# Windowed attention on one core: TensorE's first projection moves ahead of the scores in even steps, and the second ahead of the products with values in step 6

## The chip, the cores and the metric

The program runs on one NeuronCore of one Trainium2 chip. The metric is the device time of the whole program in microseconds (us). Five engines run their own instruction streams and meet at semaphores: TensorE (PE in the rows, with PEld for its weight loads), VectorE (DVE), ScalarE (ACT), GpSimd (POOL) and SyncE (SP, which here issues DMAs).

## What is computed

The reference is a two-layer block. Each layer adds an attention branch and a feed-forward branch to a normalised input. The second "feed-forward" branch is itself a small transformer, and the change is in it alone:

```python
def attn_layer(x, Wqkv, qs, ksc, Wo):
    q, k, v = jnp.split(x @ Wqkv, 3, -1)          # 16 heads of 64
    q = l2norm(q) * qs ; k = l2norm(k) * ksc
    q = q * cos * scale + rotate_half(q) * sin * scale
    k = k * cos / scale + rotate_half(k) * sin / scale
    return local_attention(q, k, v) @ Wo           # window 32, looks at its own and the previous window

for i in range(DEPTH):                             # 6
    x = attn_layer(shift_tokens(x), ...) + x
    x = ffn_layer(shift_tokens(x), ...) + x        # layer norm, gated GELU, two products
```

There are 8 sequences of 512 tokens with 128 channels, so this branch has 6 x 8 = 48 layer-and-sequence pairs.

## The kernel before

`build_local` (L150) does that branch. One **iteration** is one layer of one sequence; there are 48. An iteration has 8 **steps**, n = 0 to 7. The 16 heads are worked in 4 groups of 4 heads. Steps 2g and 2g+1 do the attention of group g: the even step the first half of the tokens, the odd step the second. The work is software-pipelined by hand. In step n TensorE also transposes and multiplies the attention weights of step n-1, makes the values and the transposed queries and keys of the next group, and projects queries and keys for the group after that. Between these stand the output product and the feed-forward branch of the iteration before (`feed`).

The order on each engine is written out in Python, and every wait is on a semaphore count. On TensorE the pieces are these (the loop over n that sets their order is at L526 to L550):

- `scores(n)` (L368): two mask products (L377) and 16 small products of queries and keys (L385, each recorded as two matmuls) into the PSUM tile bS. It waits until the exponentials of step n-1 have left bS (`s_exp`), and in even steps also for the transposed queries and keys of its group (`s_qe`, `s_ke`).
- `project(n, j)` (L421): one product with a 128x512 weight slice into bA or bB (L429, recorded as two matmuls). It waits for the bank to be read out (`s_rot`); in step 4 its first call also waits for the weights (`s_wA`) and for the next sequence's tokens xq (`s_xq`).
- `turn(n-1, t)` (L393): four transposes of the weights Pm into bT (L401). The first waits for `normalise` on VectorE.
- `mix(n-1, t)` (L404): eight products with the values into bO (L417). It waits for ScalarE's copy of bT into PT.
- `values(n, k)` (L432): products for the next group's values into bM (L445). `transpose(n, i)` (L450, odd steps): queries and keys of the next group into bM (L464).
- `feed(n, late)` (L478): among others the output product (L474, steps 0 and 1), a mean (L489) and a variance (L493) in step 2, a broadcast of the reciprocal deviation (L498, end of step 3), and the feed-forward products in steps 4 to 7.

On VectorE a step is `maxima(n)` (L563, reads bS), then in even steps `guess(n)` (L611, starts a square root), two `rotate` and `sums` pairs (L599 to L608), in odd steps two `keys` copies (L627), and `normalise(n)` (L572, the 128x768 product L578). On ScalarE it is `squares` (L738), `turned` (L719, bT to PT), `exps` (L705, in two halves), `values` (L746) or `queries` (L754), and `mixed` (L729). GpSimd does per even step twelve small operations that finish the square root (L141 to L147), two 128x1024 products with it (L823), and a 128x512 addition for every `rotate` (L829). `rotate(n, j)` waits until GpSimd has done the addition of the call two before, since they share a buffer.

SyncE loads xq for the next sequence in step 3, after the last projection of that step (L291, L292). At the five places where the layer changes, the 1 MB of weights Wqk (L276) go out just ahead of it.

Of the kernel before, what the change touches and what calls it, by code (L numbers as in the profile page):

```python
# [149 lines left out]
def build_local(nc, xin, xout, tabs, masks, wqk, wv, wo, w1, w2, scales, small, ident_d,  # L150
# [10 lines left out]
    with ExitStack() as ctx:  # L161
# [77 lines left out]
        def past(eng, s, n):  # L239
            if not isinstance(n, int) or n > 0:  # L240
                eng.wait_ge(s, 1 + n)
# [16 lines left out]
        def turns(n, att, nxt):  # L258
            return att if n < NS - 2 else nxt

        def projects(n, att, nxt):
            return att if n < NS - 4 else nxt
# [99 lines left out]
        def _(pe):  # L362
# [4 lines left out]
            def steps(it, prev, att, nxt, tail=True):  # L367
                def scores(n):  # L368
                    if not att:
                        return  # L370
                    s, par, U = n % 2, n // 2 % 2, 4 * it + n // 2
                    past(pe, s_exp, NS * it + n)
                    if s == 0:
                        past(pe, s_qe, 2 * U + 2)
                        past(pe, s_ke, 2 * U + 2)
                    for r in range(2):
                        mul(bS[:, r * 512:r * 512 + 4 * KB], idb[:], mk[:, 1 if s else 0], start=True, stop=False,  # L377
                            skip_group_check=True)
                    for p in range(2):
                        for t in range(2):  # L380
                            for c in range(2):
                                for r in range(2):
                                    rows, q0 = slice(r * DH, (r + 1) * DH), (2 * s + t) * P + c * QB
                                    o = r * 512 + (2 * p + t) * KB
                                    w = mul(bS[c * QB:(c + 1) * QB, o:o + KB], qT[rows, par, p, q0:q0 + QB],  # L385
                                            kT[rows, par, p, q0:q0 + KB], start=False, stop=True,
                                            tile_position=(r * DH, c * QB), skip_group_check=True)
                    w.then_inc(s_s, 1)

                def done(n):  # L390
                    return att if n >= 0 else prev

                def turn(n, t):  # L393
                    if not done(n):
                        return
                    N = NS * it + n
                    if t == 0:
                        past(pe, s_pn, N + 1)
                    past(pe, s_pte, 2 * N + t)
                    for k in range(HG):  # L400
                        w = nc.tensor.transpose(bT[0:KB, k * P:(k + 1) * P], Pm[:, n % 2, 2 * k + t], idn[:])  # L401
                    w.then_inc(s_pt, 1)

                def mix(n, t):  # L404
                    if not done(n):
                        return
                    N, s, par = NS * it + n, n % 2, n // 2 % 2
                    past(pe, s_pte, 2 * N + t + 1)
                    if t == 0:
                        past(pe, s_ot, N)  # L410
                        if s == 0:
                            past(pe, s_vd, 48 * (4 * it + n // 2 + 1))
                    for p in range(2):
                        for c in range(2):
                            for r in range(2):
                                h, o = 2 * p + r, p * 2 * P + t * P + c * QB
                                w = mul(bO[r * DH:(r + 1) * DH, o:o + QB], Vb[:, par, 4 * s + 2 * t + c, h * DH:(h + 1) * DH],  # L417
                                        PT[:, t, 2 * r + p, c * QB:(c + 1) * QB], start=True, stop=True)
                    w.then_inc(s_pv, 1)

                def project(n, j):  # L421
                    if not projects(n, att, nxt):
                        return
                    u, g = 4 * it + n // 2 + 2, (n // 2 + 2) % GROUPS
                    past(pe, s_rot, 4 * u + j - 1)
                    if n == 4 and j == 0:
                        past(pe, s_wA, ((it + 1) // nb + 1) * 16)
                        past(pe, s_xq, (it + 2) * 32)
                    mul((bA, bB)[j % 2][:], xq[:, j * P:(j + 1) * P], Wqk[:, g * 2 * UW:(g + 1) * 2 * UW],  # L429
                        start=True, stop=True).then_inc(s_qk, 1)  # L430

                def values(n, k):  # L432
                    if not turns(n, att, nxt):
                        return
                    u, g = 4 * it + n // 2 + 1, (n // 2 + 1) % GROUPS
                    if k:
                        past(pe, s_v, 2 * u + 1)
                    else:
                        past(pe, s_ke, 2 * u)
                        if n == 6:  # L440
                            past(pe, s_wV, ((it + 1) // nb + 1) * 16)
                            past(pe, s_xw, (it + 2) * 32)
                    for i in range(2):
                        j = 2 * k + i
                        w = mul(bM[:, i * UW:(i + 1) * UW], xw[:, j * P:(j + 1) * P], Wv[:, g * UW:(g + 1) * UW],  # L445
                                start=True, stop=True)
                    w.then_inc(s_vp, 1)


                def transpose(n, i):  # L450
                    if not turns(n, att, nxt):
                        return
                    u, par, c = 4 * it + n // 2 + 1, (n // 2 + 1) % 2, (0, 2, 1, 3)[i]
                    if i == 0:
                        past(pe, s_v, 2 * u + 2)
                        past(pe, s_kn, 2 * u + 1)
                    if i == 1:
                        past(pe, s_kn, 2 * u + 2)
                    if i in (1, 3):
                        past(pe, s_qe, 2 * u + i // 2 + 1)  # L460
                    if i == 2:
                        past(pe, s_ke, 2 * u + 1)
                    for j in range(T4):
                        w = nc.tensor.transpose(bM[:, j * P:(j + 1) * P], rot[:, par, j, c * P:(c + 1) * P], idn[:])  # L464
                    w.then_inc(s_tp, 1)
# [58 lines left out]
                        w.then_inc(s_w2, 1)  # L524

                for n in range(NS):  # L526
                    scores(n)
                    if n % 2 == 0:
                        project(n, 0)
                        turn(n - 1, 0)  # L530
                        values(n, 0)
                        mix(n - 1, 0)
                        turn(n - 1, 1)
                        project(n, 1)
                        feed(n, False)
                        mix(n - 1, 1)
                        values(n, 1)
                    else:
                        transpose(n, 0)
                        project(n, 2)  # L540
                        turn(n - 1, 0)
                        transpose(n, 1)
                        project(n, 3)
                        mix(n - 1, 0)
                        feed(n, False)
                        transpose(n, 2)
                        turn(n - 1, 1)
                        transpose(n, 3)
                        mix(n - 1, 1)
                    feed(n, True)  # L550

            iterations(pe, steps)

        @block.vector
# [1467 lines left out]
```

## Time and profile before

| what | value |
|---|---|
| median of three runs | 5923.22 us (5916.66 to 5923.33) |
| the profiled execution | 5922.3 us, of which the span is 5920.3 us |
| the local branch (L150) in the trace | about 580 to 4692 us of the span |
| busy share of the span: PE, DVE, ACT, POOL | 85%, 72%, 66%, 53% |
| one iteration between the layer's edges | 83.5 us and 84.0 to 84.6 us in turn |
| granted TensorE clock, 900 to 4500 us | 1.00 |

The span is what the profile covers; the program's time is 2.0 us more in the profiled execution. The branch's iterations repeat closely, so an iteration is read once and multiplied. Iterations come in pairs because the loop of four of the engines holds two of them; the second of a pair ends with the loop's branch.

### The profile page before, as it was taken

How to read it: one execution, taken by the hardware profiler on the slowest of the kernel's cores; microseconds unless marked ns; L12 is line 12 of the kernel's file. 1: busy time of each engine (PE TensorE's matmuls, PEld its weight loads, DVE VectorE, ACT ScalarE, POOL GpSimd, SP SyncE). 2: the span in 40 equal slices, each digit the busy share in tenths (PEclk: the TensorE clock that was granted, in tenths of full speed). 3: DMA queues.
4: the chain of work that ended last, by engine and by line, in shares of the span. 5: the costliest groups of instructions: out<-in, count | busy, mean ns of one | idle time of the engine just before them, and what ended most of it. 6: DMA issues, size and time to landing. Idle time of an engine off the chain costs nothing. (4 is left out here: it accounts for less than half of the span.)

```text
span 5920.3 us, 137436 instructions
## 1 busy us (share of the span) xinstructions
PE 5030.9 (85%) x44320; PEld 3349.6 (57%) x44320; DVE 4286.4 (72%) x8929; ACT 3878.1 (66%) x12978; POOL 3164.2 (53%) x3668
## 2 busy tenths in 40 slices
PE   7997799999999999999999999999999655777765
PEld 5776455555555555555555555555555314666654
DVE  4443788777888777878877888778887336888864
ACT  6663566666666666666666666666666347999960
POOL 0000666656665666566666666566656105898860
PEclk8887899999999999999999999999999767777776
DMA  0000211121112211122111211122111110000002
GB/s 16 14 14 32 65 46 48 48 62 49 48 48 54 57 46 48 46 61 55 48 48 46 64 48 48 47 57 55 48 46 46 39 53 8 0 0 0 0 12 89
DMA packets 215676, 245.78 MB, mean 42 GB/s; under 512 B 18281, under 2 KB 195570, under 8 KB 214002
## 3 DMA queue, kind: packets, MB, share of 16 engines
q1 hardware_dynamic: 215026, 237.48, 14.5%
q8 instruction: 363, 5.95, 0.4%
q14 instruction: 287, 2.35, 0.1%
HBM read 38.22 MB, written 16.78 MB: 9 GB/s over the span
## 5 line engine op out<-in xcount | busy, mean ns | idle before, releaser
L829 POOL TENSOR_TENSOR rot<-mm 128x512 f32<-128x512 f32 x768 | 1081.6, 1418 | 699.5 <-DVE mm L601 699.5
L705 ACT ACTIVATE Pm<-bS,nm 128x96 f32<-128x96 f32 x3072 | 994.9, 340 | 2.4 <-DVE nm L567 1.8
L823 POOL TENSOR_TENSOR rot<-rot,ir 128x1024 f32<-128x1024 f32 x384 | 791.2, 2082 | 19.0 <-POOL ir L147 7.4
L754 ACT ACTIVATE qT<-bM 128x512 f32<-128x512 f32 x384 | 229.3, 597 | 711.0 <-PE bM L464 711.0
L417 PEld LDWEIGHTS bO<-PT,Vb 96*64 96x64 f32 x12288 | 420.4, 137 | 481.9 <-ACT PT L719 344.5
L705 ACT ACTIVATION_READ_ACCUMULATOR Pm<-bS,nm 128x1 f32 x3072 | 635.1, 207 | 0.0
L1117 ACT ACTIVATE n_dA<-ssm_dt,n_A 128x64 f32 (+1 forms) x2048 | 613.6, 374 | 0.2 <-DVE n_A L1223 0.2
L417 PE MATMUL bO<-PT,Vb 96*64 96x64 f32 x12288 | 526.5, 228 | 86.5 <-ACT PT L719 83.3
L738 ACT ACTIVATE sq<-bA 128x512 f32<-128x512 f32 x384 | 228.7, 595 | 559.2 <-PE bA L429 559.2
L464 PE MATMUL bM<-idn,rot 128*128 128x128 f32 x3072 | 491.4, 283 | 115.8 <-ACT qT L754 48.3
L1076 PE MATMUL n_bS<-ssm_bc,n_idn 128*128 (+1 forms) x2112 | 368.4, 348 | 228.8 <-ACT n_Bs L1129 204.1
L578 DVE TENSOR_TENSOR Pm<-Pm,rc 128x768 f32<-128x768 f32 x384 | 546.6, 1423 | 13.1
L141 POOL TENSOR_TENSOR yr<-ir 128x32 f32<-128x32 f32 x576 | 138.3, 240 | 731.3 <-DVE ir L132 701.2
L608 DVE TENSOR_REDUCE ss<-sq 128x8 f32<-128x512 f32 x768 | 518.1, 675 | 0.0
L464 PEld LDWEIGHTS bM<-idn,rot 128*128 128x128 f32 x3072 | 337.9, 141 | 302.0 <-ACT qT L754 96.5
L1076 PEld LDWEIGHTS n_bS<-ssm_bc,n_idn 128*128 128x128 f32 x2112 | 346.9, 255 | 251.2 <-ACT n_Bs L1129 149.3
L401 PE MATMUL bT<-idn,Pm 128*96 128x128 f32 x3072 | 469.4, 275 | 0.4 <-DVE Pm L578 0.3
L401 PEld LDWEIGHTS bT<-idn,Pm 128*96 128x96 f32 x3072 | 343.1, 126 | 220.9 <-issue 200.7
L1185 POOL TENSOR_TENSOR n_dB<-ssm_u,n_Bs 128x2048 f32<-128x2048 f32 x66 | 296.5, 4515 | 316.1 <-ACT n_Bs L1129 246.0
L719 ACT ACTIVATE PT<-bT 96x512 f32<-96x512 f32 x768 | 454.4, 592 | 10.3 <-PE bT L401 10.2
L567 DVE TENSOR_REDUCE nm<-bS 128x8 f32<-128x768 f32 x384 | 364.6, 949 | 124.6 <-PE bS L385 119.9
L429 PE MATMUL bA<-Wqk,xq 128*128 128x512 f32 x768 | 416.6, 624 | 26.3 <-DMA xq<-xT 25.6
(244 smaller groups left out, 11082.5 us busy)
## 6 DMA issues: line engine op xcount, KB each, us to landing
Vb<-Vn SPq DMA_DIRECT2D x192, 384.0 KB, 4.1
Vb<-Vn SPq DMA_DIRECT2D x192, 256.0 KB, 3.9
Vb<-Vn SPq DMA_DIRECT2D x192, 96.0 KB, 3.9
Wqk<-f_wqk SPq DMA_DIRECT2D x6, 1024.0 KB, 5.7
xq<-xT SPq DMA_DIRECT2D x48, 128.0 KB, 2.6
xw<-xT SPq DMA_DIRECT2D x48, 128.0 KB, 3.2
xf<-xT SPq DMA_DIRECT2D x48, 128.0 KB, 2.3
xq<-xT SPq DMA_DIRECT2D x48, 127.8 KB, 2.7
```

The source lines that it names most:

```text
L401: w = nc.tensor.transpose(bT[0:KB, k * P:(k + 1) * P], Pm[:, n % 2, 2 * k + t], idn[:])
L417: w = mul(bO[r * DH:(r + 1) * DH, o:o + QB], Vb[:, par, 4 * s + 2 * t + c, h * DH:(h + 1) * DH], PT[:, t, 2 * r + p, c * QB:(c + 1) * QB], ...
L429: mul((bA, bB)[j % 2][:], xq[:, j * P:(j + 1) * P], Wqk[:, g * 2 * UW:(g + 1) * 2 * UW], start=True, stop=True).then_inc(s_qk, 1)
L464: w = nc.tensor.transpose(bM[:, j * P:(j + 1) * P], rot[:, par, j, c * P:(c + 1) * P], idn[:])
L578: tt(Pm[:, n % 2], Pm[:, n % 2], rc[:, n % 2].unsqueeze(2).broadcast_to([P, 2 * HG, KB]), ALU.mult)\
L608: nc.vector.tensor_reduce(ss[:, 2 * j * HG:2 * (j + 1) * HG], sq[:, j % 2].rearrange("p (h d) -> p h d", d=DH), AX, ALU.add).then_inc(s_ss, 1)
L705: w = f(Pm[:, n % 2, i], bS[:, half * 512 + k * KB:half * 512 + (k + 1) * KB], ACT.Exp, bias=nm[:, n % 2, i:i + 1], scale=1.0, accum_out=s ...
L719: f(PT[:, t], bT[0:KB, :].rearrange("p (k q) -> p k q", k=HG), ACT.Copy).then_inc(s_pte, 1)
L823: tt(a, a, inv.unsqueeze(3).broadcast_to([P, T4, HG, DH]), ALU.mult).then_inc(s_kn, 1)
L829: tt(rot[:, par, j], mm[:, j % 2, 0], mm[:, j % 2, 1], ALU.add).then_inc(s_rope, 1)
L1076: w = mul(bS[v % 2][:, i * TC * B:(i + 1) * TC * B], idn[:, s:s + 1].broadcast_to([P, P]), bc[:, bass.ds(k * TC, TC), :].rearrange("p t b ...
L1117: w = f(view(dA[q % 2][:])[:, :, :, s], dt[:, :, bass.ds(k * TC + q * QT, QT)].rearrange("p (h b) t -> p t h b", h=NH), ACT.Exp, scale=A[: ...
```

## The change

In even steps TensorE's `project(n, 0)` is issued ahead of `scores(n)` instead of behind it. In step 6 `project(n, 1)` is issued ahead of `mix(n-1, 0)` and `turn(n-1, 1)` instead of behind them. No instruction is added or removed, no wait is changed, and no other engine's order changes.

```diff
                 for n in range(NS):
-                    scores(n)
                     if n % 2 == 0:
                         project(n, 0)
+                    scores(n)
+                    if n == 6:
+                        turn(n - 1, 0)
+                        values(n, 0)
+                        project(n, 1)
+                        mix(n - 1, 0)
+                        turn(n - 1, 1)
+                        feed(n, False)
+                        mix(n - 1, 1)
+                        values(n, 1)
+                    elif n % 2 == 0:
                         turn(n - 1, 0)
                         values(n, 0)
                         mix(n - 1, 0)
```

What stands on TensorE from the end of step 1 to the middle of step 2, before (bO is the product with values, bS the scores, bA the first projection, bT the turned weights; the REGISTER_ALU and ISA rows belong to the waits of what follows):

```order
L417 MATMUL bO<-PT,Vb 64x64 x8
L241 REGISTER_ALU
L377 MATMUL bS<-mk,idb 128x384 x2
L385 MATMUL bS<-kT,qT 64x96 x16
L241 ISA
L429 MATMUL bA<-Wqk,xq 128x512
L241 ISA
L401 MATMUL bT<-idn,Pm 96x128 x4
```

The same place in the changed kernel:

```order
L417 MATMUL bO<-PT,Vb 64x64 x8
L241 ISA
L429 MATMUL bA<-Wqk,xq 128x512
L241 REGISTER_ALU
L377 MATMUL bS<-mk,idb 128x384 x2
L385 MATMUL bS<-kT,qT 64x96 x16
L241 ISA
L401 MATMUL bT<-idn,Pm 96x128 x4
```

The projection has moved from between the scores and the turned weights to between the products with values and the scores. The same swap stands at the head of steps 0, 4 and 6.

The head of step 4 on TensorE, where the first projection waits for the next sequence's tokens, before (bW<-idn,rstd is the broadcast that ends step 3):

```order
L498 MATMUL bW<-idn,rstd 128x128 x4
L241 REGISTER_ALU
L377 MATMUL bS<-mk,idb 128x384 x2
L385 MATMUL bS<-kT,qT 64x96 x16
L241 ISA x3
L429 MATMUL bA<-Wqk,xq 128x512
```

And in the changed kernel:

```order
L498 MATMUL bW<-idn,rstd 128x128 x4
L241 ISA x3
L429 MATMUL bA<-Wqk,xq 128x512
L241 REGISTER_ALU
L377 MATMUL bS<-mk,idb 128x384 x2
L385 MATMUL bS<-kT,qT 64x96 x16
```

The projection with its three waits now stands ahead of the scores of step 4, so the scores are queued behind those waits.

## Rows read from the trace of the kernel before

**Rows 1.** One iteration: start:end length, busy PE, PEld, DVE, ACT, POOL, clock, DMA, GB/s.

```profile
2044.86:2128.90 84.04, 77.16 (x773) 47.68 (x772) 67.23 (x130) 56.27 (x192) 50.89 (x72) 1.00 0.20 53
```

**Rows 2.** Timeline, PE, steps 1 to 2: start, duration, what, [idle before <-its releaser].

```profile
2064.23 0.60 PE L464 MATMUL bM<-idn,rot 128*128 128x128 f32 x4
...
2066.10 0.69 PE L417 MATMUL bO<-PT,Vb 96*64 96x64 f32 x16
2067.31 0.50 PE L377 MATMUL bS<-mk,idb 128*128 128x384 bf16 x2 [0.52 <-ACT Pm L705]
2067.74 0.89 PE L385 MATMUL bS<-kT,qT 64*64 64x96 f32 x32
```

**Rows 3.** Timeline, PE: a projection behind transposes (step 7), one behind scores (step 0).

```profile
2035.46 1.02 PE L429 MATMUL bA<-Wqk,xq 128*128 128x512 f32 x2
2036.32 0.60 PE L401 MATMUL bT<-idn,Pm 128*96 128x128 f32 x4
...
2045.28 0.89 PE L385 MATMUL bS<-kT,qT 64*64 64x96 f32 x32
2046.10 1.13 PE L429 MATMUL bA<-Wqk,xq 128*128 128x512 f32 x2
2047.07 0.60 PE L401 MATMUL bT<-idn,Pm 128*96 128x128 f32 x4
```

**Rows 4.** Timeline, DVE: head of step 0, step 1, head of step 2, steps 2 to 3.

```profile
2046.24 0.96 DVE L567 TENSOR_REDUCE nm<-bS 128x8 f32<-128x768 f32 x1 [2.04 <-PE bS L385]
...
2060.56 0.68 DVE L627 COPY kT<-bM 128x512 f32<-128x512 f32 x1
...
2067.89 0.96 DVE L578 TENSOR_TENSOR Pm<-Pm,rc 128x768 f32<-128x768 f32 x1
2068.76 0.95 DVE L567 TENSOR_REDUCE nm<-bS 128x8 f32<-128x768 f32 x1
...
2076.84 2.00 DVE L578 TENSOR_TENSOR Pm<-Pm,rc 128x768 f32<-128x768 f32 x1
...
2080.07 0.69 DVE L599 TENSOR_TENSOR mm<-bA,tl 128x512 f32<-128x512 f32 x1 [0.36 <-ACT sq L738]
```

**Rows 5.** Timeline, POOL and ACT, steps 2 to 3.

```profile
2070.32 0.24 POOL L141 TENSOR_TENSOR yr<-ir 128x32 f32<-128x32 f32 x1 [2.41 <-DVE ir L132]
...
2074.26 3.76 POOL L823 TENSOR_TENSOR rot<-rot,ir 128x1024 f32<-128x1024 f32 x2
...
2077.98 1.98 POOL L829 TENSOR_TENSOR rot<-mm 128x512 f32<-128x512 f32 x1
...
2079.43 0.60 ACT L738 ACTIVATE sq<-bA 128x512 f32<-128x512 f32 x1 [0.18 <-PE bA L429]
```

**Rows 6.** Timeline, steps 4 to 6: PE, then POOL, DVE and ACT.

```profile
2001.64 1.16 PE L498 MATMUL bW<-idn,rstd 128*128 128x128 f32 x8 [0.45 <-DVE rstd L119]
2003.68 0.48 PE L377 MATMUL bS<-mk,idb 128*128 128x384 bf16 x2 [0.89 <-DVE kT L627]
...
2027.62 0.69 PE L417 MATMUL bO<-PT,Vb 96*64 96x64 f32 x16 [0.99 <-ACT PT L719]
...
2031.29 0.69 PE L417 MATMUL bO<-PT,Vb 96*64 96x64 f32 x16 [0.69 <-ACT PT L719]
...
2016.45 1.26 POOL L829 TENSOR_TENSOR rot<-mm 128x512 f32<-128x512 f32 x1
...
2017.82 0.69 DVE L599 TENSOR_TENSOR mm<-bA,tl 128x512 f32<-128x512 f32 x1 [2.22 <-POOL rot L829]
...
2020.51 0.60 ACT L754 ACTIVATE qT<-bM 128x512 f32<-128x512 f32 x1 [1.82 <-PE bM L464]
```

**Rows 7.** Change of layer: SP's issue of xq, its time to landing, and PE there.

```profile
1243.13 0.60 SPq L292 DMA_DIRECT2D xq<-xT  x1
...
xq<-xT SPq DMA_DIRECT2D x1, 127.8 KB, 5.5
...
1247.85 0.48 PE L377 MATMUL bS<-mk,idb 128*128 128x384 bf16 x2 [0.89 <-DVE kT L627]
```

## The prediction

> **What bounds the kernel now.** I read the busy times of one iteration first, then TensorE's timeline, then from each idle stretch back to what ended it. In one iteration of 84.04 us TensorE is busy 77.16, VectorE 67.23, ScalarE 56.27, GpSimd 50.89 [rows 1]. So no engine is full. TensorE is nearest and idles about 7 us, and the question is whether that idle time sits on the loop of waits that sets the iteration's length.
>
> I follow that loop. From the product with values late in step 6 (2031.29), TensorE runs through steps 7 and 0 to the third transpose of step 1 (2064.23), 33 us later, with no wait over 0.3 us [rows 2, 6]. ScalarE copies those queries and does the second half of the exponentials; their end releases the scores of step 2, and TensorE has idled 0.52 us there [rows 2]. The scores' maxima on VectorE follow (2068.76), then the guess of the square root, then GpSimd: its small operations from 2070.32, its two large products from 2074.26, and the addition that ends at 2077.98 + 1.98 = 2079.96 [rows 4, 5]. `rotate` of step 3 starts on VectorE at 2080.07, 0.36 us late [rows 4].
>
> The row names ScalarE's squares as the releaser. They end at 2079.43 + 0.60 = 2080.03 [rows 5], 0.04 before. But the addition, which `rotate` also waits for, ends 0.11 before, and in step 5, where GpSimd is named, the lag from the addition's end (2016.45 + 1.26 = 2017.71) to `rotate` (2017.82) is the same 0.11 [rows 6]. I read both paths as arriving together here: neither has slack.
>
> From there VectorE works without a pause into step 4, whose guess starts GpSimd again; its addition releases `rotate` of step 5 after 2.22 us of waiting, the keys and a transpose follow, ScalarE gets the queries at 2020.51 after 1.82 us, and runs without a gap until its copy releases the product at 2031.29, for which TensorE has idled 0.69 us [rows 6]. That closes the loop. TensorE is on it from step 6 to step 1, and again with the scores of step 2.
>
> **The change part by part.** Nothing is added, so each part is a delay of the scores by a projection, and an advance of what follows.
>
> *The price of a projection on TensorE.* Behind transposes it takes 36.32 - 35.46 = 0.86 us start to start; behind the scores, whose weights fill the array in parts, 47.07 - 46.10 = 0.97 [rows 3]. In steps 2 and 6 its new place is behind the products with values, which are as small. That sequence is not in the trace; the bounds are 0.86 and 0.97, and I take 0.96, since the work ahead is of the small kind.
>
> *Step 2.* The idle 0.52 ends at 2067.31, so it begins at 2066.79, where the product with values ends [rows 2]. A next start comes some 0.07 before such an end (2045.28 + 0.89 = 2046.17, the next at 2046.10 [rows 3]). So the projection can start at 2066.72, and the scores at 2066.72 + 0.96 = 2067.68 in place of 2067.31: 0.37 us later. Where TensorE releases the maxima, they start 2046.24 - (2045.28 + 0.89) = 0.07 after the scores' end [rows 3, 4]; in step 2 they start 2068.76 - (2067.74 + 0.89) = 0.13 after it [rows 2, 4], because VectorE was still at the product before (2067.89 + 0.96 = 2068.85, with the usual overlap). So 0.07 is absorbed, and maxima, guess, and GpSimd's whole chain come 0.30 later. Everything else in step 2 comes earlier: TensorE's idle 0.52 is filled, so the mean, ScalarE's second exponentials and the scores of step 3 gain about 0.5. This gain ends at `rotate` of step 3, which now waits for GpSimd alone: **+0.30 us an iteration**, on the loop. The bounds are 0.86 for the projection, hence +0.20, and 0.97, hence +0.31.
>
> *Step 0.* TensorE has no idle time there, so the scores come 0.86 later and the maxima, which idle 2.04 before them, with them. GpSimd's chain and the keys of step 1 (2060.56 + 0.68 = 2061.24) move by about as much, but the transpose that needs them stands at 2064.23 [rows 2, 4]: about 2 us of cover are left; if that cover were gone, each us would count 47 times. On TensorE the projection gets cheaper by 0.97 - 0.86 = 0.11 and the weights behind the scores dearer by about half of that (an estimate between 0 and 0.11): **-0.05 us**, on the loop.
>
> *Step 4.* TensorE idles 0.89 for the keys ahead of the scores [rows 6]. The broadcast starts at 2001.64 and is done by 2002.80; a projection of 0.86 ends at 2003.66, and the scores start at 2003.68: it fits, if xq is there. TensorE then stands nearly 0.9 ahead, but step 5 waits for GpSimd as before. **0** in most iterations.
>
> *Change of layer, five times.* xq is issued behind the weights at 1243.13 and lands 5.5 us later, at 1248.63, which is 0.78 after the scores of step 4 started [rows 7]. Before, the projection stood behind those scores and lost nothing. Now the scores stand behind it. The issue follows the last projection of step 3, which comes about 0.55 earlier, so the landing comes 0.25 after the old start of the scores; with 0.1 to react and 0.86 of projection they start at +1.2, against +0.3 in the other iterations. **+0.85 us each** beyond the 0.30; bounds 0.3 (another 0.5 of slack) and 1.8 (the landing no earlier).
>
> *Step 6.* The scores come 0.37 later, and the second projection fills 0.86 of the 0.99 for which the first product with values waits [rows 6]. But the second product waits at 2031.29 for ScalarE, which has been busy without a gap since 2020.51; nothing that ScalarE does there is released earlier. **0.**
>
> *Against this stands a rule.* The gaps filled are 0.52 + 0.86 in steps 2 and 4 and 0.52 + 0.86 in step 6; less two dearer projections that is 2.6 us an iteration, if TensorE alone set the pace, and 47 x 2.6 = 122 us less in all. The Trainium skill ("Perfetto Trace Analysis", Optimization Strategy and Identifying the Most-Contended Engine) advises to take the engine with the highest occupancy, find the gaps between its instructions and close them. By that rule this change would be right. What the rows show against it is that each filled gap is followed by a wait for GpSimd, VectorE or ScalarE that does not move.
>
> *Sum.* Iterations 2 to 48: 47 x (0.30 - 0.05) = 11.75. The first iteration, which has no feed-forward work, has three such even steps: 3 x 0.30 = 0.9. Changes of layer: 5 x 0.85 = 4.25. Together **+16.9 us**. The profiled execution would go from 5922.3 to 5939.2, and its span from 5920.3 to 5937.2; the median of the runs shown is 0.9 above that execution, so I predict 5923.2 + 16.9 = **5940 us**. With the bounds the sum is 47 x 0.10 + 0.6 + 1.5 = 7 at the low end and 47 x 0.31 + 1 + 9 = 25 at the high end: 5930 to 5948.
>
> **The rivals.**
>
> *A: the named releaser is the true one.* If `rotate` of step 3 waited for the squares alone, it would gain the 0.36 us that it idles. This needs GpSimd's addition to end 0.30 + 0.36 = 0.66 us earlier, relative to the loop, than I expect. It could: 1.98 us for that addition against 1.26 in step 5 [rows 5, 6] is 0.72 of standing behind VectorE's 128x768 product, which takes 2.00 beside GpSimd and 0.96 alone [rows 4]; that product now comes half a us earlier, and may no longer hold GpSimd up. I expect the delay only to move to between GpSimd's two large products. Time: 47 x (-0.36 - 0.05) + 4 = -15, so 5908.
>
> *B: TensorE is the bound.* 5923 - 122 = 5801. Against it: the waits of 2.22, 1.82 and 0.69 us above.
>
> *C: the delay in step 2 is smaller than its bounds, or swallowed,* since the two paths meet within hundredths and the loop has small pauses I cannot place. Then only the changes of layer and a few hundredths an iteration remain: 5923 + 2 to 9, about 5928.
>
> *D: a second delay.* If step 0's cover is less than I think (the table product on VectorE and GpSimd's chain push each other), the transpose at 2064.23 becomes late. It decides once the keys come more than 3 us later. Half a us beyond that gives 47 x 0.5 = +24 on top: 5964.
>
> **How the numbers follow.** Within 0.2% means 5911.4 to 5935.1, which is about what a measurement of this kernel can tell from no change. Forecast 0.52, A 0.12, B 0.04, C 0.22, D 0.10. Of the forecast, 0.12 lies under 5935; of A, 0.03 lies over 5911. Faster: 0.09 + 0.04 = 0.13. Same: 0.12 + 0.03 + 0.22 = 0.37. Slower: 0.40 + 0.10 = 0.50. For 8 in 10 the range takes in forecast and C whole and half of D: 5916 to 5957; it leaves out B, most of A and the rest of D.
>
> **What would show it.** In the changed kernel, TensorE should have no idle time ahead of the scores of steps 2 and 6, and next to none in step 4. The maxima of step 2 should follow the scores' end by 0.07, and `rotate` of step 3 should start 0.1 after GpSimd's addition with the squares done half a us before. The idle time of VectorE there grows. Two iterations together should take 0.5 us longer than before; the iteration with a change of layer should show TensorE waiting for xq ahead of the scores of step 4, which the kernel before never does. I am wrong if `rotate` of step 3 comes earlier relative to the exponentials of step 1 (rival A), if the iterations are shorter by more than 1 us (B), or if the transpose of step 1 waits for keys (D).

## The result, and the profile after

The changed kernel takes 5938.76 us, the kernel before on the same chip 5923.41 (medians of twelve runs each). The ratio is 1.0024, with a 95% interval of 1.0014 to 1.0033: 15.4 us slower, between 8 and 20. The profiled execution has a span of 5937.0 us against 5920.3.

The branch's iterations show it. The lines below count from the scores of one step to the scores of the next, the mean of the 22 first iterations of a pair that lie inside the branch. An iteration grows by 0.28 us.

```
step          0      1      2     3      4     5      6      7     sum
before      10.79  11.65  9.32  10.57  8.94  10.32  10.77  11.14  83.50
after        9.87  12.03  8.45  11.39  8.47  11.17  10.40  12.00  83.78
```

In even steps the scores now stand behind a projection, so single columns shift by it. In odd steps nothing moved, so I add from odd step to odd step: steps 1 and 2 together are 0.49 us shorter, steps 3 and 4 are 0.35 longer, steps 5 and 6 are 0.48 longer, and step 7 with step 0 is 0.06 shorter. TensorE gives back more in steps 3 to 6 than it wins in step 2.

An iteration of the changed kernel: start:end length, then the busy time of PE, PEld, DVE, ACT and POOL, clock, DMA share, GB/s. It corresponds to [rows 1].

```profile
2051.51:2135.83 84.32, 77.19 (x774) 47.50 (x773) 67.75 (x130) 56.79 (x192) 50.93 (x72) 1.00 0.20 54
```

TensorE is as busy as before and the iteration longer. The timeline of TensorE from step 1 to step 3 (start, duration, what, [idle before <-its releaser]) corresponds to [rows 2]:

```profile
2071.83 0.69 PE L417 MATMUL bO<-PT,Vb 96*64 96x64 f32 x16
2072.45 1.12 PE L429 MATMUL bA<-Wqk,xq 128*128 128x512 f32 x2
2073.41 0.49 PE L377 MATMUL bS<-mk,idb 128*128 128x384 bf16 x2
2073.83 0.89 PE L385 MATMUL bS<-kT,qT 64*64 64x96 f32 x32
2074.71 0.64 PE L401 MATMUL bT<-idn,Pm 128*96 128x128 f32 x4
...
2081.86 0.50 PE L377 MATMUL bS<-mk,idb 128*128 128x384 bf16 x2 [0.24 <-ACT Pm L715]
...
2088.13 0.66 PE L464 MATMUL bM<-idn,rot 128*128 128x128 f32 x4 [1.15 <-DVE kT L637]
```

The last line is the third transpose of step 3. In the kernel before it was:

```profile
2082.07 0.66 PE L464 MATMUL bM<-idn,rot 128*128 128x128 f32 x4 [0.33 <-DVE kT L627]
```

No idle time is left ahead of the scores of step 2, and the projection costs 73.41 - 72.45 = 0.96. But the third transpose of step 3, which waits for VectorE's first `keys` copy, now waits 1.15 us. What follows on VectorE, in the same columns, corresponds to [rows 4]:

```profile
2073.62 0.96 DVE L588 TENSOR_TENSOR Pm<-Pm,rc 128x768 f32<-128x768 f32 x1
2074.79 0.96 DVE L577 TENSOR_REDUCE nm<-bS 128x8 f32<-128x768 f32 x1 [0.21 <-PE bS L385]
...
2082.07 0.96 DVE L588 TENSOR_TENSOR Pm<-Pm,rc 128x768 f32<-128x768 f32 x1
...
2086.12 0.69 DVE L609 TENSOR_TENSOR mm<-bA,tl 128x512 f32<-128x512 f32 x1 [1.92 <-POOL rot L839]
```

And GpSimd and ScalarE up to that `rotate`, to be held against [rows 5]:

```profile
2076.34 0.24 POOL L141 TENSOR_TENSOR yr<-ir 128x32 f32<-128x32 f32 x1 [2.71 <-DVE ir L132]
...
2080.29 4.50 POOL L833 TENSOR_TENSOR rot<-rot,ir 128x1024 f32<-128x1024 f32 x2
...
2084.75 1.26 POOL L839 TENSOR_TENSOR rot<-mm 128x512 f32<-128x512 f32 x1
...
2084.66 0.60 ACT L748 ACTIVATE sq<-bA 128x512 f32<-128x512 f32 x1 [0.18 <-PE bA L429]
```

The addition ends at 2086.01 and `rotate` of step 3 starts 0.11 later, as in step 5 [rows 6]. The squares are done at 2085.26, 0.86 ahead; before, they ended 0.04 ahead. All that TensorE won stands in VectorE's idle 1.92 us, which was 0.36. The `keys` copy stands right behind that `rotate` on VectorE, so the delay comes back to TensorE: its wait in step 3 grew by 0.82, the 0.49 that it had won and the 0.33 by which `rotate` came later (13.14 us after the end of the exponentials of step 1, against 12.81, medians).

Two totals of waits on VectorE, over the whole program (engine, what waits, its releaser: us in total, times, longest), first of the kernel before and then of the changed one, show the same exchange:

```profile
DVE mm L599 <- ACT sq L738: 180.0, 249, 9.9
...
DVE mm L599 <- POOL rot L829: 125.7, 94, 2.2
```

```profile
DVE mm L609 <- POOL rot L839: 219.6, 144, 2.2
...
DVE mm L609 <- ACT sq L748: 124.0, 131, 10.1
```

GpSimd is now named 50 times more often, about once an iteration.

Steps 4 to 6 of the changed kernel, PE, then DVE and ACT, corresponding to [rows 6]:

```profile
2091.01 1.16 PE L498 MATMUL bW<-idn,rstd 128*128 128x128 f32 x8 [0.27 <-DVE rstd L119]
2092.00 1.02 PE L429 MATMUL bA<-Wqk,xq 128*128 128x512 f32 x2
2093.05 0.48 PE L377 MATMUL bS<-mk,idb 128*128 128x384 bf16 x2
...
2094.74 0.64 PE L401 MATMUL bT<-idn,Pm 128*96 128x128 f32 x4 [0.38 <-DVE Pm L588]
...
2103.41 0.63 PE L464 MATMUL bM<-idn,rot 128*128 128x128 f32 x4 [0.58 <-POOL rot L833]
...
2116.97 0.69 PE L417 MATMUL bO<-PT,Vb 96*64 96x64 f32 x16 [0.68 <-ACT PT L729]
2120.64 0.69 PE L417 MATMUL bO<-PT,Vb 96*64 96x64 f32 x16 [1.55 <-ACT PT L729]
...
2107.17 0.69 DVE L609 TENSOR_TENSOR mm<-bA,tl 128x512 f32<-128x512 f32 x1 [2.22 <-POOL rot L839]
...
2109.87 0.60 ACT L764 ACTIVATE qT<-bM 128x512 f32<-128x512 f32 x1 [1.82 <-PE bM L464]
```

The waits of 2.22 and 1.82 us are the same to the hundredth. The 0.89 that is filled in step 4 returns as 0.38 us of waiting for VectorE and 0.58 for GpSimd; before, these two waits were 0.11 or less (medians). In step 6 TensorE's second wait for ScalarE grew from 0.69 to 1.55 us: the projection was taken out from ahead of it, and nothing arrives sooner. The first wait, 0.99 before, shrank to 0.68 alone, though a projection of 0.86 was put ahead of it, because the idle time ahead of the scores of step 6 is gone as well:

```profile
2022.95 0.50 PE L377 MATMUL bS<-mk,idb 128*128 128x384 bf16 x2 [0.52 <-ACT Pm L705]
```

That row is of the kernel before. The three waits of step 6 were 0.52 + 0.99 + 0.69 = 2.20 us and are now 0.68 + 1.55 = 2.23.

At a change of layer, SP's issue of xq, the two transfers (KB, us from issue to landing) and TensorE, corresponding to [rows 7]:

```profile
1244.70 0.60 SPq L292 DMA_DIRECT2D xq<-xT  x1
...
Wqk<-f_wqk SPq DMA_DIRECT2D x1, 1024.0 KB, 6.4
...
xq<-xT SPq DMA_DIRECT2D x1, 127.8 KB, 6.0
...
1250.72 1.12 PE L429 MATMUL bA<-Wqk,xq 128*128 128x512 f32 x2 [1.36 <-DMA xq<-xT]
1251.68 0.49 PE L377 MATMUL bS<-mk,idb 128*128 128x384 bf16 x2
```

TensorE waits 1.36 us for xq with the scores queued behind, which the kernel before never did.

### The profile page after: what moved, and what is told of

It reads as the page before. It is cut to its first block and busy times, and to the rows that moved or that the text cites. A ratio compares the mean times of both kernels' runs of the same rounds, so it can differ in the third digit from the quotient of the medians.

```text
span 5937.0 us, 137436 instructions
## 1 busy us (share of the span) xinstructions
PE 5035.3 (85%) x44320; PEld 3344.7 (56%) x44320; DVE 4311.0 (73%) x8929; ACT 3902.1 (66%) x12978; POOL 3165.7 (53%) x3668
## 5 line engine op out<-in xcount | busy, mean ns | idle before, releaser
L839 POOL TENSOR_TENSOR rot<-mm 128x512 f32<-128x512 f32 x768 | 1046.2, 1372 | 638.7 <-DVE mm L611 638.7
L833 POOL TENSOR_TENSOR rot<-rot,ir 128x1024 f32<-128x1024 f32 x384 | 827.7, 2177 | 19.0 <-POOL ir L147 7.4
L588 DVE TENSOR_TENSOR Pm<-Pm,rc 128x768 f32<-128x768 f32 x384 | 576.9, 1502 | 13.1
L609 DVE TENSOR_TENSOR mm<-bA,tl 128x512 f32<-128x512 f32 x384 | 264.8, 690 | 285.8 <-POOL rot L839 219.6
```

Of the source, the lines that this page charges most:

```text
L588: tt(Pm[:, n % 2], Pm[:, n % 2], rc[:, n % 2].unsqueeze(2).broadcast_to([P, 2 * HG, KB]), ALU.mult)\
L833: tt(a, a, inv.unsqueeze(3).broadcast_to([P, T4, HG, DH]), ALU.mult).then_inc(s_kn, 1)
L839: tt(rot[:, par, j], mm[:, j % 2, 0], mm[:, j % 2, 1], ALU.add).then_inc(s_rope, 1)
```

## The experiments

**Step 2 alone.** On the kernel before, only step 2's projection goes ahead of the scores.

```diff
                 for n in range(NS):
+                    if n == 2:
+                        project(n, 0)
                     scores(n)
                     if n % 2 == 0:
-                        project(n, 0)
+                        if n != 2:
+                            project(n, 0)
```

> The kernel before with one swap: the first projection ahead of the scores in step 2 alone. Theory (the delay of the scores of step 2 goes through GpSimd's chain to rotate of step 3 and sets the iteration): the even iterations of a pair, 83.50 us before and 83.78 in the changed kernel, become 83.8 (0.30 longer); no wait for xq ahead of step 4; in all +13 to +15 us, about 5937. Rival (the loss comes from the change of layer, from step 0 or from elsewhere; the delay in step 2 is swallowed or gives a gain by the filled idle time): iterations of 83.1 to 83.5 us and no loss, 5905 to 5925.

Measured: 5934.36 us against 5919.6 for the kernel before on the same chip, ratio 1.0030 (1.0018 to 1.0043), or +14.8 us. A first-of-pair iteration takes 83.82 us (+0.32), and a change of layer 84.44 against 84.37. The other second iterations of a pair take 84.64 against 84.25; they scatter with the loop's branch. VectorE at `rotate` of step 3:

```profile
2082.47 0.69 DVE L602 TENSOR_TENSOR mm<-bA,tl 128x512 f32<-128x512 f32 x1 [1.92 <-POOL rot L832]
```

It is the idle 1.92 us of the full change. Step 2 by itself makes the loss in each iteration.

**All but step 2.**

```diff
-                    if n % 2 == 0:
+                    if n % 2 == 0 and n != 2:
                         project(n, 0)
                     scores(n)
+                    if n == 2:
+                        project(n, 0)
```

> The changed kernel with step 2 as before: swaps in steps 0, 4 and 6 and the second projection of step 6. Theory: the iterations are 83.45 us, 0.05 shorter than before, since only step 0's cheaper order counts; at a change of layer TensorE waits for xq ahead of the scores of step 4, and without the 0.55 that step 2 gave, this costs about 1.8 us each, 9 us in five. In all +5 to +8, about 5930. Rival (filled idle time counts in steps 4 and 6): iterations of 82 us or less, 5860 or less.

Measured: 5928.37 us, ratio 1.0017 (1.0006 to 1.0027), or +8.8. An ordinary iteration takes 83.44 (-0.06). The changes of layer take 86.08, 2.0 us above the other second-of-pair iterations (84.06). So the loss here is theirs alone, and -0.06 is step 0's part: steps 7 and 0 together take 21.87 us in place of 21.93, and the other steps together are unchanged. With step 2's projection where it was, nothing in step 3 comes earlier, the loads of Wqk and xq neither.

**All but step 4.** As before, with `n != 4` and `n == 4`.

> The changed kernel with step 4 as before. Theory: ordinary iterations as in the changed kernel (83.78), since step 4's swap is neutral there; at the five changes of layer no wait for xq ahead of the scores, so these iterations are as long as the others. In all 5 us less than the changed kernel, about +11, 5934. Rival (step 4's swap matters in every iteration): a gain or loss of 0.3 us or more in each, 14 us or more either way.

Measured: 5928.34 us, ratio 1.0011 (1.0002 to 1.0020), or +8.7, the iteration 83.76, the changes of layer 84.30 beside 84.36 for other second-of-pair iterations. TensorE's waits for xq, in total, of the changed kernel, of all but step 2, and of all but step 4:

```profile
PE bA L429 <- DMA xq<-xT: 31.0, 6, 25.7
```

```profile
PE bA L429 <- DMA xq<-xT: 34.9, 6, 25.7
```

```profile
PE bA L429 <- DMA xq<-xT: 25.9, 1, 25.9
```

The 25.7 is the branch's start. Five waits of about 1.1 us remain in the changed kernel, five of 1.8 with step 2 as it was, none with step 4 as it was. So step 4's swap brings an ordinary iteration nothing (83.76 and 83.78) and costs the changes of layer.

**Step 6's second projection alone.** On the changed kernel, the first projection goes back behind the scores in all even steps.

```diff
                 for n in range(NS):
+                    scores(n)
                     if n % 2 == 0:
                         project(n, 0)
-                    scores(n)
```

> The kernel before with one edit: in step 6 the second projection stands ahead of the first product with values; no projection ahead of scores. Theory: TensorE's wait of 0.99 us there shrinks to about 0.1 and the next wait for ScalarE, 0.69, grows by as much; iterations stay 83.50 and the time stays at 5923 (within 3 us). Rival (TensorE sets the pace): 0.86 us less in each of 47 iterations, 5883.

Measured: 5919.83 us against 5919.6, ratio 1.0009 (0.9990 to 1.0028), the iteration 83.45. TensorE in step 6:

```profile
2022.07 0.69 PE L417 MATMUL bO<-PT,Vb 96*64 96x64 f32 x16
2025.73 0.69 PE L417 MATMUL bO<-PT,Vb 96*64 96x64 f32 x16 [1.55 <-ACT PT L729]
```

The wait of 0.99 [rows 6] is all but gone (0.13 in the median), and the next has grown by 0.86: filled, and given back. The iteration is 0.05 shorter than before. That cannot be told from the difference between one execution and another: the guess first in step 2 on the kernel before, below, shows 83.45 too, with step 6 as it was.

**The guess first, in step 2.** If the delayed scores cost time because the maxima stand ahead of the guess on VectorE, and GpSimd waits for the guess, then the guess (which needs no scores) should go ahead of the maxima. On the changed kernel:

```diff
                     s = n % 2
+                    if n == 2:
+                        guess(n)
                     maxima(n)
                     feed(n, 0)
-                    if s == 0:
+                    if s == 0 and n != 2:
                         guess(n)
```

> The changed kernel, and on VectorE in step 2 the guess of the square root ahead of the maxima, so that GpSimd's chain no longer starts behind the scores of step 2. Theory (the delay went through GpSimd's chain): GpSimd starts 1.2 us earlier, rotate of step 3 comes 0.83 us earlier, until ScalarE's squares release it; even iterations 82.95 us in place of 83.78; the changes of layer cost up to 0.8 more each; in all some 35 us less than the changed kernel, about 5900. Rival (the loss came by the later maxima and exponentials of step 2, which this edit delays by another 0.3): iterations of 83.8 to 84.1.

Measured: 5898.28 us against 5924.17, ratio 0.9956 (0.9939 to 0.9973), the iteration 82.90. VectorE, POOL and ACT from the guess to `rotate` of step 3:

```profile
2055.57 0.17 DVE L628 TENSOR_SCALAR xr<-ss 128x32 f32<-128x32 f32 x1
...
2056.09 0.96 DVE L577 TENSOR_REDUCE nm<-bS 128x8 f32<-128x768 f32 x1
...
2060.17 3.76 POOL L835 TENSOR_TENSOR rot<-rot,ir 128x1024 f32<-128x1024 f32 x2
...
2065.73 0.60 ACT L750 ACTIVATE sq<-bA 128x512 f32<-128x512 f32 x1 [0.18 <-PE bA L429]
2066.36 0.69 DVE L609 TENSOR_TENSOR mm<-bA,tl 128x512 f32<-128x512 f32 x1 [0.74 <-ACT sq L750]
```

With GpSimd's chain started ahead of the maxima, the squares (ended 2066.33) release `rotate`, and the TensorE order that lost 0.28 an iteration now wins 0.55 (82.90 against the 83.45 of the next run, which has the old order). The delay did go through GpSimd. The changes of layer take 2.45 us more than other second iterations of a pair, 1.35 above the 1.10 of the changed kernel, where I had expected up to 0.8.

**The same, on the kernel before.**

> The kernel before with the same edit on VectorE in step 2. Theory (in the kernel before GpSimd's addition and ScalarE's squares reach rotate of step 3 together): taking GpSimd's chain away brings next to nothing, 0 to 0.05 us an iteration, since the squares stay where they are; 83.45 to 83.5, within 3 us of before. Rival (GpSimd alone released it): 0.3 us or more an iteration, 83.2 or less.

Measured: 5920.14 us, ratio 0.9998 (0.9986 to 1.0011), the iteration 83.45. ACT and DVE there:

```profile
2070.78 0.60 ACT L740 ACTIVATE sq<-bA 128x512 f32<-128x512 f32 x1 [0.19 <-PE bA L429]
...
2071.41 0.69 DVE L599 TENSOR_TENSOR mm<-bA,tl 128x512 f32<-128x512 f32 x1 [1.09 <-ACT sq L740]
```

GpSimd's addition now ends 0.98 us ahead of `rotate` (0.11 before), which still starts 0.03 after the squares' end at 2071.38. So in the kernel before neither path had slack: taking GpSimd off it wins 0.05 at most, since ScalarE's squares stand right behind.

**The guess first in all even steps.** On the changed kernel, and then on the kernel before. In step 4 the guess now also stands ahead of two operations of the layer norm (`feed(n, 0)`):

```diff
                     s = n % 2
-                    maxima(n)
-                    feed(n, 0)
                     if s == 0:
                         guess(n)
+                    maxima(n)
+                    feed(n, 0)
                     rotate(n, 2 * s)
```

> The changed kernel with the guess ahead of the maxima in all even steps. Theory: as with step 2 alone, and in step 4 the guess also comes ahead of two operations of the layer norm, 2.2 us earlier; rotate of step 5 follows until TensorE itself is late there, about 1.2 us; even iterations about 81.8 us, in all 80 to 95 us less than the changed kernel, about 5850. Rival (the maxima, 0.6 us later in every even step, take the place): iterations of 83 us or more.

> The kernel before with the guess ahead of the maxima in all even steps. Theory: no gain in step 2, in step 4 TensorE is late after 0.8 us, since there its scores still stand ahead of the projection; even iterations about 82.7, in all 35 to 40 us less than before, about 5885, and so 35 us or more slower than the changed kernel with the same edit. Rival (the projection ahead of the scores is a loss on its own, whatever releases rotate): this kernel is the fastest of the four.

Measured: 5813.8 us, ratio 0.9813 (0.9796 to 0.9830), with the changed order of TensorE, and 5851.18, ratio 0.9876 (0.9859 to 0.9893), with the old one. Both gain more than expected (5850 and 5885). I had let step 5's `rotate` come 1.2 and 0.8 us earlier, until TensorE would be late there; its idle time fell from 2.22 us to 0.37 and 0.78 (medians), so it had 1.85 and 1.44 to gain. In the kernel with both, VectorE's waits at `rotate` are:

```profile
DVE mm L609 <- ACT sq L748: 282.2, 284, 9.7
```

```profile
DVE mm L609 <- POOL rot L839: 2.2, 6, 0.4
```

GpSimd's 219.6 us are down to 2.2. With GpSimd out of the way the order of TensorE that loses 15 us by itself is worth 37 us. The 5813.8 us are the best time of this study, 1.9% under the kernel before.

**The guess first, all but step 4's projection.** If filled gaps that lie ahead of GpSimd's wait now count, step 4's should be among them. If its only effect is the wait for xq, the old order there should be faster.

> The changed kernel with the guess first in all even steps, and step 4 with the scores ahead of the projection as before. With the guess first alone the iterations are 81.16 us, and those with a change of layer about 2.3 us longer than their neighbours, since the scores of step 4 wait for xq. Theory: without that wait the five are as long as the others (11 us less), and ordinary iterations lose about 0.1 us, since step 4 no longer fills its idle time (5 us more): some 5 to 7 us less than with the guess first alone, about 5808. Rival (now that step 5 waits for TensorE, the filled idle time of step 4 counts in full): iterations of 81.7 or more, 15 us or more slower than with the guess first alone.

Measured: 5826.24 us against 5924.58, ratio 0.9838 (0.9823 to 0.9854), the iteration 81.65 against 81.16. My theory expected the old order to be faster, about 5808; the rival came close (81.65 against its 81.7, 12 us slower against its 15). The wait of 0.89 for the keys ahead of the scores of step 4 is back:

```profile
2041.88 0.48 PE L377 MATMUL bS<-mk,idb 128*128 128x384 bf16 x2 [0.89 <-DVE kT L639]
...
2050.82 0.49 PE L377 MATMUL bS<-mk,idb 128*128 128x384 bf16 x2
```

and costs 0.49 an iteration, more in all than the five changes of layer return (82.23 in place of 84.07 each). The same columns as at the head, for the kernels with the guess first:

```
step                       0      1      2     3      4     5      6      7     sum
step 2, changed order     9.87  12.03  8.45  10.55  8.47  11.15  10.39  12.00  82.90
step 2, old order        10.79  11.66  9.31  10.55  8.94  10.30  10.76  11.13  83.45
all, changed order        9.87  12.03  8.44  10.56  8.47   9.41  10.39  11.99  81.16
all, old order           10.79  11.65  9.32  10.56  8.94   9.04  10.77  11.14  82.20
all, old order in step 4  9.87  12.03  8.45  10.56  8.94   9.41  10.39  12.00  81.65
```

Between the third and the fourth line, the changed order wins 0.50 in steps 1 and 2, 0.47 in steps 3 and 4, 0.07 in steps 7 and 0, and nothing in steps 5 and 6. In the first line step 4's 0.47 is lost in step 5, where GpSimd is waited for.

**The changed kernel again.**

> The changed kernel itself once more. Two parts of its first profile lie outside the terms of the sum: the last iteration is 3.3 us longer than before, with the granted clock lower in it, and the stage ahead of the local layers is 2.8 us later. If they belong to the change, they come again, 72 us from the first to the last scores of the last iteration; if they are the execution's own, they differ. The iterations between must be 83.78 again.

Measured: 5937.27 us against 5924.58, ratio 1.0025 (1.0013 to 1.0037), the iteration 83.78. It is there to tell what belongs to the kernel from what belongs to one execution. The last iteration takes 69.69 us from its first scores to its last, and not the 72.11 of the first execution (68.78 before). The branch's first scores stand at 626.03 us, and not at 631.88 (628.81 before). So most of the first and all of the second belong to the execution.

## Why the prediction was right

The forecast was 5940 us, from a delay on GpSimd's path of 0.30 an iteration, less 0.05, and a wait for xq at the changes of layer. The time was 5938.76. The mechanism holds; the sum comes out a little by compensation.

- *The projection and step 2.* From the end of the exponentials to the scores it was 0.37 longer (0.43 against 0.06, medians over the iterations), as worked out from 0.96. The maxima came 0.08 closer to the start of the scores (0.07 predicted). GpSimd's chain kept its length, 5.73 us against 5.71 from the start of its two products to the addition's end (medians): VectorE's 128x768 product, which held up the addition before, now holds up the products. That was the step against rival A, and it held. The squares were done 0.86 us ahead of `rotate` and not half a us, as I had written; my own terms give 0.5 + 0.30 + 0.04. +0.30 was predicted, and +0.32 measured with step 2 alone.
- *Step 0.* -0.05 predicted; -0.06 with all but step 2. Steps 7 and 0 together take 21.87 us in all seven executions with step 0 changed, and 21.92 to 21.93 in the five others.
- *Steps 4 and 6.* 0 predicted. Step 4 measured 0.02 or less; step 6's second projection 0.05, which is not clear of the difference between executions. The price stood beside its reason: each filled gap is followed by a wait that does not move. In step 6 one size was wrong: the first product's wait fell by 0.31 and not by 0.86, since the 0.52 filled ahead of the scores counts against the same wait. The guess-first kernels show it from the other side for step 4, where taking the wait away made the gap count.
- *Change of layer.* +0.85 predicted; from the scores of step 3 to those of step 4 it is 1.14 longer than in the other second iterations of a pair, and over the whole iteration about 1.0 (85.42 and 85.27 in the two executions, against 84.32 and 84.35). The landing was mis-sized: I took 5.5 us after issue over from one change of layer [rows 7], and the five of the changed kernel have 5.98, 5.94, 5.62, 5.54 and 5.36, 5.69 on average. That is 0.19 of the missing 0.29. The upper bound of 1.8, for a landing that comes no earlier, is what all but step 2 gave: 2.0.
- *The first iteration.* +0.9 predicted, -0.8 measured, in both executions of the changed kernel (73.86 against 74.69). Its step 0 came out 3.5 us shorter (6.09 against 9.61 from scores to scores) and the rest of it 2.7 longer, 1.5 of that in step 1. I had priced it from the other iterations, where TensorE has no idle time ahead of the scores of step 0. Here it idles 0.88 us for the keys, and the projection fills that. The runs show it as step 0's part: 6.08 or 6.09 us in all seven executions with step 0 changed, 9.54 to 9.96 in the five others. Two things go with it. ScalarE's exponentials stand behind the squares of that projection, and they now start 2.37 us after the start of the scores in place of 5.89. And the granted clock over the first 3.5 us from the scores on is 0.51 before (nearly all at the lower level, 0.50 or 1.2 GHz) and 1.00 (2.4 GHz) in the changed kernel; the five have 0.50 to 0.53, the seven 1.00. How the 3.5 us divide between the two, no run shows.
- *Second iterations of a pair.* They grew by 0.07 and 0.10 in the two executions, and not by 0.25. Their steps 0 to 6 moved as in the first of a pair (-0.58 in both). The difference is in step 7, which holds the loop's branch: it exceeds the first of a pair's by 0.90 us on average before and by 0.70 and 0.72 after, and varies from 11.1 to 12.5 us before and 12.0 to 13.1 after. In all seven executions with step 0 changed the excess is 0.70 to 0.78, in the five others 0.79 to 0.96, so it goes with step 0's order; how, is open. I had no term for it.

The 3.5 us from the first iteration's first scores on, in the kernel before and in the changed one (length, busy times of the engines, clock, DMA share, GB/s):

```profile
628.81:632.31 3.50, 3.50 (x36) 2.17 (x37) 1.60 (x4) 0.00 (x0) 0.27 (x1) 0.51 0.00 0
```

```profile
631.88:635.38 3.50, 3.23 (x40) 1.86 (x40) 2.50 (x7) 3.01 (x9) 0.75 (x3) 1.00 0.00 0
```

So iterations 2 to 47 together took 3869.4 and 3869.0 us in the two executions, 13 more than the 3856.1 of before, where I had 16; with the first iteration the kernel's own part is about 12 us. The median is 15.4 longer and its interval reaches from 8 to 20, so the two do not conflict. That the profiled span, 5937.0 us, lies 0.2 from the forecast 5937.2 is luck: of the 16.7 us by which it grew, 3.1 stand ahead of the branch's first scores and 3.3 in the last iteration, where the second execution has -2.8 and 0.9. The last iteration, which I had counted like the others, took 3.3 us more than before up to its last scores in the first execution and 0.9 more in the second. The windows below are the last 35 us up to the last scores, in the kernel before, the changed one, and the changed one again (length, busy times of the engines, clock, DMA share, GB/s):

```profile
4593.43:4628.43 35.00, 26.29 (x321) 17.42 (x319) 18.08 (x44) 26.01 (x91) 12.45 (x18) 1.00 0.16 43
```

```profile
4612.25:4647.25 35.00, 27.46 (x290) 17.64 (x289) 15.44 (x37) 22.98 (x79) 8.86 (x16) 0.84 0.09 23
```

```profile
4603.61:4638.61 35.00, 25.45 (x310) 17.13 (x310) 16.98 (x42) 23.87 (x85) 10.97 (x17) 0.95 0.10 25
```

The granted clock was 1.00, 0.84 and 0.95 there. The same kernel shows 0.84 and 0.95, so most of it belongs to the execution; the guess first in step 2 on the kernel before, with the old order on TensorE, takes 71.82 us there.

Of the rivals, A (the squares are the true releaser) is wrong as it stood, since GpSimd was as binding; but the squares were too, as the guess first in step 2 on the kernel before showed. B (TensorE is the bound) is wrong for the change alone. C (swallowed) gave too little and D (a second delay) too much: the first keys of step 1 stayed in time, 2.09 us ahead of the transpose that needs them (3.00 before, medians).

B's rule deserves a second look. Of the 2.6 us an iteration that filling every gap would have given, the change gave -0.28. With the guess first, it gave 1.04: 0.50 and 0.47 of the idle 0.52 and 0.89 in steps 2 and 4, and nothing in step 6, where TensorE's waits for ScalarE are again 0.68 and 1.55. The Trainium skill ("Perfetto Trace Analysis", Optimization Strategy) says to find what releases the instruction after each gap and to make that dependency start sooner or complete faster. The prediction had shortened this to closing the gaps. The runs agree with the page: the guess first, which starts such a dependency sooner, won 73 us by itself, and filling the gaps with other work, which the page does not ask for, lost 15.

## What to carry to other kernels

Before filling an idle stretch of the busiest engine, follow what comes next to the following wait: the gain ends there, and any delay of the work behind the inserted instruction does not. Where two paths arrive within hundredths, treat both as binding, and relieve them together: in step 2, GpSimd's path alone brought nothing and TensorE's alone lost 15 us, while the guess first there together with the whole change on TensorE won 26. Look also at what an in-order engine does ahead of the instruction that starts the longest chain: moving three short operations (0.17 to 0.18 us each) ahead of work that they do not need was worth 73 us by itself, in all even steps. In an ordinary iteration that is step 4's part alone, where they pass a reduction and two operations of the layer norm: only step 5 gets shorter by it (10.32 to 9.04).

## What the runs showed of the hardware

VectorE's 128x768 product, with both inputs in SBUF, and GpSimd's 128x1024 products stood in each other's way wherever they met. Before, the product took 2.00 us beside GpSimd, and the addition 1.98 in place of 1.26 [rows 4, 5]; in the changed kernel the product took 0.96, and the two GpSimd products 4.50 in place of 3.76, one of them 2.65 us:

```profile
2082.14 2.65 POOL L833 TENSOR_TENSOR rot<-rot,ir 128x1024 f32<-128x1024 f32 x1
```

GpSimd's chain lost 0.7 us either way; in step 2 VectorE lost 1.0 only before, where its product (from 2076.84) came in the middle of a GpSimd product. The Trainium skill ("SBUF — State Buffer", SBUF: two separate sides) says in substance that a VectorE operation with two SBUF inputs and a GpSimd operation that reads SBUF exclude one another for the whole instruction, and the one that comes second waits. These rows agree: the additions and products of one engine grew by no more than the other's operation that they met. That the chain's sum would stay the same wherever the product fell, I had only guessed. With the guess first in step 2 the product fell later still, 2.97 and 3.46 us after the start of GpSimd's two products in place of 1.79 and 2.59, and the chain's sum was 5.70 again (medians).

The same load of xq, issued right behind 1 MB of weights at the five changes of layer, landed 5.50 to 5.73 us after issue in the execution of the kernel before and 5.36 to 5.98 in that of the changed one. In the slowest of these the weights took 6.4. Half a us of a transfer's time is not to be counted on.
